# Additive attention: the exp one tanh later, and TensorE's transposes and token products one group later

**Profiler page.** The page is one execution under the profiler, slowest core; times in us unless marked ns, Lnnn a source line. Parts: engine busy times, 40 slices in busy tenths (PEclk is TensorE's granted clock), DMA queues, the critical chain, the costliest instruction groups (busy, mean ns, idle before and its releaser), DMA issues. The chain is left out here.

```text
span 5549.2 us, 50932 instructions; the slowest of 8 cores (5524.5 to 5549.2 us)
## 1 busy us (share of the span) xinstructions
PE 4436.9 (80%) x16058; PEld 1436.1 (26%) x16058; DVE 4763.6 (86%) x4767; ACT 3124.2 (56%) x4090; POOL 2772.1 (50%) x1280
## 2 busy tenths in 40 slices
PE   4888888888788866987788899877887777777676
PEld 1222222222222222222222222222233333333323
DVE  5999999999999867999999999999768777776332
ACT  4444444444444454554555555455469999999332
POOL 4777777777777625777777777777400000000000
PEclk7556565565666685556676555666679999999786
DMA  2222222222212103223232232222100000000534
GB/s 50 61 60 62 60 59 62 60 69 53 67 54 69 50 16 79 68 71 79 68 82 68 67 80 71 79 71 67 48 1 1 1 1 1 1 1 1 169 135 133
DMA packets 186930, 318.09 MB, mean 57 GB/s; under 512 B 28932, under 2 KB 40086, under 8 KB 186280
## 3 DMA queue, kind: packets, MB, share of 16 engines
q1 hardware_dynamic: 186664, 314.83, 20.8%
HBM read 201.22 MB, written 4.46 MB: 37 GB/s over the span
## 5 line engine op out<-in xcount | busy, mean ns | idle before, releaser
L632 POOL TENSOR_TENSOR arena<-xT,arena 128x1024 f32<-128x1024 f32 x1024 | 2405.1, 2355 | 875.2 <-DVE xT L566 432.3
L482 ACT ACTIVATE ps<-arena,na 128x512 f32<-128x512 f32 x2048 | 1415.3, 692 | 1889.5 <-DVE xT L566 1864.4
L566 DVE TENSOR_TENSOR_SCAN xT<-ps,arena 128x512 f32<-128x512 f32 x1792 | 2194.1, 1265 | 0.0
L375 PE MATMUL ps<-arena,pair 128*64 128x512 f32 x4096 | 1756.8, 953 | 31.6 <-ACT VY L468 19.3
L344 PE MATMUL ps<-arena 32*128 32x256 f32 x2048 | 1093.3, 630 | 492.9 <-DVE arena L549 469.8
L549 DVE TENSOR_TENSOR arena<-arena,ps 128x1024 f32<-128x1024 f32 x1024 | 1222.5, 1194 | 25.5 <-DMA arena<-arena 24.3
L344 PEld LDWEIGHTS ps<-arena 32*128 32x128 f32 x2048 | 453.9, 275 | 1906.9 <-issue 1847.8
L1206 ACT ACTIVATE arena<-arena 128x6144 f32<-128x6144 f32 (+15 forms) x128 | 620.7, 4881 | 18.1 <-DVE arena L1232 18.1
L1282 POOL TENSOR_SCALAR_AFFINE_SELECT arena<-arena 128x128 f32<-128x128 f32 x32 | 21.1, 661 | 1131.7 <-ACT arena L1198 1131.7
L1232 DVE TENSOR_SCALAR arena<-VY,arena 128x2048 f32<-128x2048 f32 (+15 forms) x512 | 456.7, 947 | 116.6 <-PE ps L1169 110.7
L1169 PE MATMUL ps<-arena,w2pick 128*32 128x512 f32 (+3 forms) x3064 | 373.1, 627 | 138.4 <-ACT arena L1198 85.7
(11 more groups left out here) (203 smaller groups left out, 2912.0 us busy)
## 6 DMA issues: line engine op xcount, KB each, us to landing
arena<-c_rows_dram SPq DMA_DIRECT2D x1024, 128.0 KB, 2.9
arena<-arena SPq DMA_DIRECT2D x416, 256.0 KB, 4.4
arena<-in_u_dram SPq DMA_DIRECT2D x39, 1024.0 KB, 14.7
VY<-in_u_dram SPq DMA_DIRECT2D x9, 1024.0 KB, 14.0
arena<-in_u_dram SPq DMA_DIRECT2D x13, 512.0 KB, 12.5
xT<-in_xT_dram SPq DMA_DIRECT2D x2, 1024.0 KB, 8.4
xT<-in_xT_dram SPq DMA_DIRECT2D x8, 256.0 KB, 6.1
residual_dram<-xT SPq DMA_DIRECT2D x1, 2048.0 KB, 6.3
```

The source lines that it names most:

```text
L375: m = e.matmul(ps[HP * u:HP * u + HP, Y0 + h, :], pair[:, :], G[:, 2 * (i % NGS) + u, :], start=(q == 0 and not seeded), stop=(q == NQ - 1))
L482: e.activation(ps[:, DK + j % NA, :], turned(d) if st.turn_b else d, ACT.Exp, scale=w["na"][:, st.kw, g, q:q + 1]).then_inc(a_ready, 1)
L566: e.tensor_tensor_scan(H[:, 2 * (i % NHS) + h, :], ps[:, DK + j % NA, :], turned(b) if st.turn_b else b, first, ALU.mult, ALU.add).then_in ...
L632: e.tensor_tensor(G[:, 2 * (i % NGS):2 * (i % NGS) + 2, :], H[:, 2 * (i % NHS):2 * (i % NHS) + 2, :], c.to_broadcast([P, 2, T]), ALU.mult) ...
```

**Starting point.**

| what | value |
| --- | --- |
| median of 3 runs | 5550.88 us (5541.46 to 5574.26) |
| the profiled execution, its span | 5549.2 us |
| whole span, busy: PE, DVE, ACT, POOL | 4436.9, 4763.6, 3124.2, 2772.1 us |
| tanh (L1206), 192 in all | 620.7 + 315.0 us busy, from 4102.7 us to the last at 5111.4 us |
| bias additions (L1232), 768 | 456.7 + 230.4 us busy |
| score products (L1169) | 373.1 + 187.5 us busy |
| exp (L1198), 48 | median 1.520 us |
| ACT idle before tanh, until the bias addition ended | 18.1 + 8.2 us |

**Computes.**

```python
f = jnp.einsum('bih,ha->bia', x, W1[:h])
g = jnp.einsum('bjh,ha->bja', x, W1[h:])
t = jnp.tanh(f[:, :, None, :] + g[:, None, :, :] + b1)        # 16 features a
scores = jnp.einsum('bija,a->bij', t, w2[:, 0]) + b2[0]
flag = jnp.tril(jnp.ones((n_seq, n_seq), dtype=x.dtype), -1)[None, :, :]
e = jnp.exp(scores) * flag
denom = jnp.sum(e, axis=-1, keepdims=True) + 1e-10
w = e / denom
return jnp.einsum('bij,bjh->bih', w, x)
```

**Patch.** TensorE's wait for the exp of the pass before moves behind its wait for the tanh of group 0. Its transposes and token products for the pass before come after group 2 in place of group 1, and `turn_out` after group 3 in place of group 2. ScalarE takes the exp after the tanh of group 1 in place of group 0. VectorE's and GpSimd's order is unchanged.

```diff
             for a in passes:
-                since(e, e_done, a.index)
                 for u in range(4):
                     e.wait_ge(th_done, 4 * a.index + u + 1)
+                    if u == 0:
+                        since(e, e_done, a.index)
                     for x, z, n in a.banks:
                         for c in range(4):
                             m = e.matmul(ps[32 * c:32 * c + 32, x, 0:n], w2pick[:, u, :],
                                          a.group(u)[:, c, x * T:x * T + n], start=(u == 0), stop=(u == 3))
                     m.then_inc(sc_mm, 1)
-                    if prev and u == 1:
+                    if prev and u == 2:
                         attend(prev)
-                    if prev and prev.last and u == 2:
+                    if prev and prev.last and u == 3:
                         turn_out(prev.blk)
                 prev = a
...
                     e.activation(t, t, ACT.Tanh).then_inc(th_done, 1)
-                    if prev and u == 0:
+                    if prev and u == 1:
                         exp(prev)
```

**Forecast.** ScalarE's chain of tanh and exp was taken to bound the attention stage. Stalls of 4.6 and 3.3 us over about 33 full passes gave 260 us, 155 at full TensorE pace; some 225 added made 5776 us, range 5700 to 5840.

**After the run.** New time over old: 1.0426, so slower.

The changed kernel takes 5790.92 us (median of 4 runs, 5788.38 to 5796.39) against 5550.32 us before (5541.46 to 5574.26). The ratio is 1.0426, with a 95% interval from 1.040 to 1.0451. The forecast was 5776 us, with a range from 5700 to 5840.

A forecast was written before the change was run, and what follows sets the result against it.

The forecast's parts named there:

- a ring of three tanh buffers: In the attention stage, group 3 reuses group 0's tanh buffer, so its bias addition waits until TensorE has read group 0.
- The stage is bound by ScalarE, with little left to win: Additive attention: ScalarE busy 986.2 of 1022.0 us with tanh and exp, so at most roughly 36 us to gain.
- The first stall: ScalarE waits ahead of group 3's tanh in a full pass: about 4.6 us, or 1.7 at TensorE's full pace.
- The second stall: ScalarE waits after the fourth tanh for group 0's bias additions of the next pass: 3.3 us per full pass.
- TensorE's pace after its wait: After waiting for the exp, TensorE runs at a lower clock pace and needs 6.49 us for group 0.
- The 155 us given for TensorE at full pace: Attention-stage total if group 0 took TensorE 3.64 us: stalls of 1.7 and 3.0 us per full pass.
- the 260 us of this sum: Attention-stage total at TensorE's lower pace: 7.9 us of stalls per full pass, over about 33 full passes.

**Why the prediction was right, and where its numbers were off.**

The main cause: the reordering empties a ring of three tanh buffers too late, and ScalarE, which the stage is bound by, waits for it. Its idle time ahead of tanh rose from 26.3 to 265.7 us, by 239.4, and the kernel by 240.6; the work of the engines did not change.

- The stage is bound by ScalarE, with little left to win. Right: ScalarE had been busy for 986.20 of 1022.0 us. Freeing TensorE from a wait could not help, as that wait had cost nothing.
- The first stall, ahead of the tanh of group 3, was forecast at 4.6 us in a full pass, or 1.7 at TensorE's full pace. Measured: 3.86 us, 155.1 us in all. With the exp alone moved, and the transposes in their old place, it was 161.0 us, and with the transposes alone moved 0.8: it belongs to the late exp. The term that was mis-sized is TensorE's time for group 0. The forecast took 6.49 us for it, the longest of ten full passes before the change, whose mean was 5.20; after the change the mean was 5.67. With 5.67 the same sum gives 3.7 us.
- The second stall, ahead of the next pass's group 0, was forecast at 3.3 us. Measured: 2.64 us in the one place where two full passes follow each other, as the sum supposes, 1.30 in the mean behind a full pass, 3.63 in the mean ahead of one, and 108.6 us in all. With the transposes at their old place it fell to 39.0. It belongs to the late transposes, whose copies hold up the bias additions queued behind them on VectorE. With those additions put ahead of the copies, the stall at group 0 fell from 107.3 to 5.0 us on one core, but the one ahead of group 1 rose from 2.1 to 68.8 us. Whether VectorE's order or its time sets that last one stays open.
- TensorE's pace after its wait is part of the price. Right: with filler products during the wait the products of group 0 took 3.64 us in every full pass, the first stall fell from 155.1 to 83.2 us, and the kernel took 5731.10 us against 5561.55 us before on that chip. But the low pace was there already (5.20 us in the mean), and the longer wait made it only a little lower. New is that ScalarE now waits for these products.
- The 155 us given for TensorE at full pace holds a slip. Both the fourth tanh and the transposes come earlier then by the same 2.85 us, so the second stall stays at 3.3 us and does not shrink to 3.0; that makes about 165 us.
- The total came out near in part by luck. The stalls of a full pass were counted 33 times, by ScalarE's busy time: 4.6 and 3.3 us give 152 and 109 us, and 155.1 and 108.6 were measured. Yet the measured 3.86 us times 33 is only 127: shorter passes stall by more than in proportion to their length, and the stall of a full pass was put too high. From the 260 us of this sum the forecast then went down to 225, on TensorE's pace. What had to come off was another thing, 26.3 us of such stalls that had been there before: 263.7 - 26.3 = 237, near the measured 240.6.

What the forecast did not say is that the costs of the two moves do not add up: 198.7 us for the exp alone, 172.7 for the transposes alone, 240.6 and not 371.4 for both. Before the change the transposes of a full pass had little slack. In the one place where two full passes follow each other, the additions behind them ended at 5086.48 us (5085.20 + 1.28) and the fourth tanh, second of the two in the first row, at 5088.87 (5074.89 + 13.98), 2.4 us later. The timeline before:

```profile
5074.89 13.98 ACT L1206 ACTIVATE arena<-arena 128x8192 f32<-128x8192 f32 x2
...
5078.66 1.09 PE L1145 MATMUL ps<-ident,arena 128*128 128x128 f32 x8
...
5085.20 1.28 DVE L1232 TENSOR_SCALAR VY<-VY,arena 128x2048 f32<-128x2048 f32 x1
```

Moving either one uses up that slack. When both move, the stall at group 3 delays the fourth tanh by 3.86 us, and so hides that much of the delay of the transposes; that this explains the whole overlap is an inference.

**What to carry to other kernels.**

Where buffers go round in a ring, count for each move how much later the buffer's reader starts, and follow it through reader and writer to the engine that bounds the stage: moving a wait off an engine that has time can put it on the one that has none. An engine's queue is part of the ring: work whose buffer is free still waits behind a copy whose input is late, and putting it first may only hand the wait to the next one in the queue. Take the stalls that the kernel before had already off the sum of the new ones, and size a term by many passes: the one row taken here, 6.49 us, was the longest of ten.

**What the runs showed of the hardware.**

TensorE's clock fell during waits of some 3 us, though not in every pass, and took different times to come back. Windows over the kernel with only the transposes late: the wait of group 2, the first and second part of its products, and a later group:

```profile
core 7: us, PE busy (x) PEld busy (x) DVE busy (x) ACT busy (x) POOL busy (x), PEclk, DMA share, GB/s
5112.50:5115.70 3.20, 0.00 (x0) 0.00 (x0) 0.00 (x0) 3.20 (x2) 0.00 (x0) 0.86 0.00 0
5115.80:5118.50 2.70, 2.70 (x16) 0.73 (x20) 0.00 (x0) 2.70 (x1) 0.00 (x0) 0.50 0.00 0
5118.50:5122.00 3.50, 3.50 (x24) 0.60 (x14) 0.00 (x0) 3.50 (x1) 0.00 (x0) 0.55 0.02 5
5128.70:5132.20 3.50, 3.50 (x33) 0.89 (x32) 3.43 (x7) 2.93 (x1) 0.00 (x0) 1.00 0.00 0
```

A granted clock of 0.50 is the lower level, 1.2 GHz, and 1.00 is 2.4 GHz. The clock fell during a wait of 3.28 us, and nearly the whole group, 6.53 us, ran at the lower level; the same group at 1.00 takes 3.64 us. In the ten full passes of this run the wait ahead of group 2 was 3.28 to 3.30 us each time; the group took 6.53 or 6.55 us in two of them, about 5.3 in five and 3.64 in three. What decides between them is open. Before the change the transposes and token products stood between groups 1 and 2, TensorE began group 2 without a wait, and it took 3.64 us in all ten. Moving that work away opened a wait, and the wait cost 1.4 us a full pass in the mean. In the changed kernel group 0 ran at 0.50 and then at 0.79 in its second part:

```profile
core 3: us, PE busy (x) PEld busy (x) DVE busy (x) ACT busy (x) POOL busy (x), PEclk, DMA share, GB/s
5158.10:5160.50 2.40, 2.40 (x12) 0.63 (x16) 0.00 (x0) 2.40 (x1) 0.20 (x1) 0.50 0.00 0
5160.50:5163.00 2.50, 2.50 (x24) 0.80 (x20) 0.00 (x0) 2.50 (x1) 0.00 (x0) 0.79 0.00 0
```

In the run with the additions ahead of the copies the cores of one die stood at a third level, 0.81, for 536 to 576 us of the 1263 us of the stage. The slowest core, over a full group's products, and over the transposes and token products:

```profile
core 1: us, PE busy (x) PEld busy (x) DVE busy (x) ACT busy (x) POOL busy (x), PEclk, DMA share, GB/s
...
5163.70:5168.00 4.30, 4.30 (x37) 1.06 (x29) 4.30 (x5) 3.37 (x1) 0.00 (x0) 0.81 0.01 4
5168.00:5173.00 5.00, 4.74 (x38) 4.46 (x35) 3.05 (x5) 5.00 (x2) 0.00 (x0) 0.81 0.00 0
```

The group that takes 3.64 us at 1.00 took 4.41 us there, and the core's stalls ahead of tanh came to 248.4 us against 230.5 on core 5 of the other die. The Trainium skill describes such a state in "TensorE: Matmul & The Clock Gate", Part 1: a peak-current limiter that holds a whole die at 13/16 of the clock, or 81%, once three of its cores run dense matmuls. The measured 0.81 agrees. That the whole die is held at once is not shown here: at 4850 to 4852 us of its own span cores 0 and 1 of that die stood at 0.81, cores 2 and 3 at 1.00. Nor was the load enough by itself: all eight cores ran such products in every run, and in the profiled execution of the changed kernel the level did not occur on any core. Other runs had it for at most 130 us of this stage. What sets it off is open.
